# A four-layer routed feed-forward kernel on one core: packed one-hots, and the first layer's time mixing rearranged

## The chip, the cores and the metric

One core of one Trainium2 chip runs the whole program. Its engines are TensorE (PE in the profile), VectorE (DVE), ScalarE (ACT), GpSimd (POOL) and SyncE (SP, which here only starts transfers). The metric is the device time of one execution in microseconds (us), the median of the runs shown. The profiler records one execution; its times count from the start of its span.

## The reference

Four layers follow one another. Each mixes over time in both directions (two scans, a division, a sigmoid gate), routes each of 1,024 tokens to its top K experts, and adds the weighted outputs of these experts to x. The mixing is the same in each layer except for the weights `w` and `u`; the expert function differs.

```python
# x: 4 x 256 x 256; f = fside (4 x 256 x 256); cond: 4 x 64; per layer l: w, u (256)
tf    = sigmoid(sum(cond, -1))                       # one number per batch
decay = exp(-exp(w)) * (0.5 + 0.5 * tf)
ek, ekv = exp(min(f, 30)), exp(min(f, 30)) * f
nf, df  = scan over time of  a = a * decay + ekv,  b = b * decay + ek
nb, db  = the same scan, backwards
euk = exp(min(u + f, 30))
num = nf + nb - ekv + euk * f
den = df + db - ek + euk
r   = sigmoid(x) * (num / max(den, 1e-8)) * (0.8 + 0.2 * tf)

h      = rmsnorm(r)          # layers 0 and 1; 2 and 3 route on r itself
logits = h @ gate_w          # 1,024 x E;  E, K = 16, 4 | 8, 2 | 16, 2 | 8, 2
w_, idx = top_k(softmax(logits), K), normalized
y      = sum over the K experts of  w_ * down_e(act(up_e(h or r)))   # layers 2, 3: and a shared expert
x      = x + y               # layer 0: x + r + y
```

In layer 0 the expert has biases `b1` and `b2`, and its up half is used plus one.

## The kernel before

Tokens lie 128 to a tile, eight tiles (`NT`). Each engine runs its own instructions in the order in which `build` writes them, and semaphores tie the engines together; there is no scheduler. What stands earlier in an engine's code blocks what stands behind it.

*Time mixing.* Time lies along the free axis, channels on partitions. A layer has four pairs (`Pair(l, p)`: one half of the channels, two batches), and `pair_phase` cuts a pair's VectorE work into nine phases: 0 prepares exps and products (512 elements wide), 1 and 2 are the forward scans of the two batches, 3 and 4 the backward scans, 5 adds and clamps the denominator, 6 and 7 take its reciprocal, 8 multiplies, which gives g. ScalarE makes the exps (`exps`) and scales the forward scans for the way back (`weigh`). TensorE transposes g into PSUM (`transpose_pair`), ScalarE copies it to `g_sb` (`stage`), and VectorE multiplies it by the sigmoid of x (`make_r`). For layer 0 all this stands ahead of the first block. For layers 1 to 3 the phases are spread over the blocks of the layer before by the table `pair_steps`, and the exps come from DRAM: `exp_of` is filled by ScalarE in layer 0, behind the gates' exp, and SP writes it out (`exp_dram`) and loads it back (`load_made`, `load_exp`).

*Routing.* TensorE transposes r (`transpose_x`) and multiplies it by the gate weights (`logits`); VectorE takes maxima and their indices, a mask, and positions from matmuls with triangular ones. Each of the 1,024 K choices gets a slot, split into `lo` (slot mod 128) and `hi` (slot / 128). Rounds of `PAIRS = 8` choices make one-hots on VectorE: `hi_tok` (8 x R, times the token's number) and `lo_hot` (8 x 128, compared with `iota16`); a matmul of the two per choice adds up the map from slots to tokens (`map_ps`, then `idx_map`). There are four rounds in layer 0 (K is 4) and two in the others. Layer 0 then also makes `emap` (the expert of each block), adds r to x, and makes `sel`, which picks a bias row.

*Blocks.* A block is 128 slots of one expert. GpSimd gathers its rows by `idx_map` and scatters its output with addition (`gather`, `scatter`); TensorE transposes it (`transpose_in`), multiplies up (`up`), transposes the activation, multiplies down. Layers have 47, 23, 31 and 23 blocks; eight gathers are issued ahead. While TensorE would be idle, `keep_busy` gives it matmuls of `bias_hi` whose result nobody reads.

*Bias split.* `b1` and `b2` are split into three bf16 parts by seven GpSimd operations (lines 502 to 513), after they are loaded at the start.

TensorE's loop over blocks:

```python
for r in range(ly.nb + 3):
    ...
    if r + 1 < ly.nb:
        transpose_in(r + 1)
    if r < ly.nb:
        up(r, up_expert)
```

## Time and profile before

| | |
|---|---|
| median of 3 runs | 792.86 us (789.87 to 794.77) |
| profiled execution | 790.45 us, its span 788.7 us |
| busy: PE, DVE, ACT, POOL | 643.6, 407.2, 299.1, 358.8 us |
| share of PE on the chain that ended last | 35% |
| first gather of layer 0 issued | 95.31 us after the start |
| first expert matmul of layer 0 | 106.78 us after the start |

A line of a timeline is one instruction or several alike in a row: its start and duration in us, engine, source line, operation, what it writes and reads, how many; in brackets how long the engine was idle just before it, and what ended that. Line 1006 (`tt`) and line 578 (`keep_busy`) are helpers that many places call, so there the tiles tell which place it is.

### The profile page before, as it was taken

To read this page: it belongs to the slowest core of one execution; us is meant where nothing else is said; L and a number is where in the kernel's file an instruction comes from. 1 tells how busy PE (TensorE), PEld (TensorE's weight loads), DVE (VectorE), ACT (ScalarE), POOL (GpSimd) and SP (SyncE) were. 2 spreads that over 40 slices of the span, in tenths; PEclk is the share of its full clock that TensorE was granted. 3 is DMA by queue.
4 is the path that set the end of the run, shared out by engine and by line. 5 is a ranking of instruction groups with operands and counts; after the bars stand their busy time and mean duration, and the time that the engine had idled before them with its cause. 6 is when DMAs were issued, how large, how long until landed. Compare 5 with 4: busy or idle time off the path is not lost.

```text
span 788.7 us, 10868 instructions
## 1 busy us (share of the span) xinstructions
PE 643.6 (82%) x2684; PEld 391.3 (50%) x2705; DVE 407.2 (52%) x832; ACT 299.1 (38%) x780; POOL 358.8 (45%) x282
## 2 busy tenths in 40 slices
PE   0033669999999985889997987889999999999991
PEld 0032335656666642455555544555555656656660
DVE  6996937676777335567825455557044111212221
ACT  3324534555555431344435434445334222222220
POOL 4200136878877503267750416778504103444332
PEclk9999879999999998899999989999989999999996
DMA  7991664656655463588755457777495101323216
GB/s 264 433 298 47 237 211 68 162 122 144 133 123 116 89 217 86 115 254 236 207 67 200 117 159 189 167 198 160 58 411 165 47 20 30 54 41 48 41 21 186
DMA packets 65928, 117.23 MB, mean 149 GB/s; under 512 B 13248, under 2 KB 43424, under 8 KB 64720
## 3 DMA queue, kind: packets, MB, share of 16 engines
q1 hardware_dynamic: 42064, 83.18, 30.8%
q0 software_dynamic: 23808, 33.35, 24.3%
q8 instruction: 29, 0.48, 0.2%
q14 instruction: 27, 0.22, 0.1%
HBM read 80.63 MB, written 35.87 MB: 148 GB/s over the span
## 4 chain that ended last, share of the span: by engine, by line
PE 35%; DMA 9%; POOL 6%; issue 6%; DVE 3%; ACT 2%; SPq 1%; ACTq 0%; POOLq 0%; DVEq 0%
PE ps L731 15%; PE ps L754 7%; PE ps L615 5%; POOL acc_dram L536 4%; DMA xg<-xin_dram,idx_map 4%; DMA acc_dram<-yb,idx_map 3%; PE ps L632 3%; POOL xg L527 2%; DMA route<-acc_dram 2%; PE ps L712 2%; PE ps L742 2%; DVE route L1006 1%; PE ps L598 1%; SPq L396 1%; PE ps L624 1%
## 5 line engine op out<-in xcount | busy, mean ns | idle before, releaser
L536 POOL DMA_INDIRECT acc_dram<-yb,idx_map x124 | 204.1, 1646 | 207.6 <-ACT yb L969 163.8
L731 PE MATMUL ps<-arena,tT 128*128 x588 | 269.3, 589 | 0.6
L527 POOL DMA_INDIRECT xg<-xin_dram,idx_map x124 | 132.4, 1068 | 70.1 <-issue 34.4
L754 PE MATMUL ps<-arena,aT 128*128 (+1 forms) x588 | 154.8, 388 | 0.0
L731 PEld LDWEIGHTS ps<-arena,tT 128*128 128x128 f32 x588 | 109.8, 198 | 79.3 <-issue 71.1
L754 PEld LDWEIGHTS ps<-arena,aT 128*128 128x128 f32 (+1 forms) x588 | 100.5, 192 | 19.6 <-issue 11.3
L941 ACT ACTIVATE s<-ps 128x256 f32<-128x256 f32 (+2 forms) x124 | 50.3, 406 | 152.3 <-PE ps L731 152.3
L1006 DVE TENSOR_TENSOR act<-s,ps 128x176 f32<-128x176 f32 (+2 forms) x85 | 40.0, 471 | 120.7 <-ACT s L941 85.1
L969 ACT ACTIVATE yb<-ps,xg 128x256 f32<-128x256 f32 x124 | 58.8, 474 | 99.7 <-PE ps L754 92.9
L712 PE MATMUL ps<-ident,xg 128*128 128x128 f32 x248 | 51.7, 292 | 38.4 <-DMA xg<-xin_dram,idx_map 24.8
L742 PEld LDWEIGHTS ps<-ident,act 128*128 128x128 f32 (+1 forms) x294 | 39.1, 139 | 57.5 <-issue 52.3
L1271 DVE COPY aT<-ps 128x512 f32<-128x512 f32 x23 | 15.9, 692 | 93.9 <-PE ps L742 93.9
L712 PEld LDWEIGHTS ps<-ident,xg 128*128 128x128 f32 x248 | 32.1, 146 | 64.5 <-issue 29.4
L578 PE MATMUL ps<-bias_hi,ones 128*128 128x512 bf16 x243 | 59.7, 401 | 3.4 <-ACT yb L969 2.7
L742 PE MATMUL ps<-ident,act 128*128 128x128 f32 (+1 forms) x294 | 53.4, 277 | 0.0
L1259 DVE TENSOR_SCALAR act<-ps 128x256 f32<-128x256 f32 x47 | 20.0, 425 | 54.1 <-ACT s L941 54.0
L572 PE MATMUL ps<-ident,arena 128*128 128x128 f32 x16 | 4.5, 433 | 50.2 <-DVE arena L1052 50.2
L1006 DVE TENSOR_TENSOR route<-route 128x512 f32<-128x512 f32 (+1 forms) x52 | 41.1, 813 | 7.2 <-ACT route L808 4.6
L323 DVE TENSOR_TENSOR x_sb<-x_sb,route 128x512 f32<-128x512 f32 x16 | 10.9, 690 | 62.6 <-DMA route<-acc_dram 62.6
L615 PE MATMUL ps<-arena,route 128*128 128x512 f32 (+1 forms) x96 | 42.0, 576 | 1.5 <-ACT act L881 1.5
L578 PEld LDWEIGHTS ps<-bias_hi,ones 128*128 128x128 bf16 x253 | 25.5, 104 | 33.4 <-issue 6.5
L1046 DVE RECIPROCAL route<-route 128x256 f32<-128x256 f32 x24 | 41.9, 1746 | 0.1
(161 smaller groups left out, 710.2 us busy)
## 6 DMA issues: line engine op xcount, KB each, us to landing
arena<-in_w SPq DMA_DIRECT2D x18, 768.0 KB, 6.1
arena<-in_w SPq DMA_DIRECT2D x4, 3072.0 KB, 20.0
arena<-in_w SPq DMA_DIRECT2D x17, 480.0 KB, 6.8
route<-exp_dram SPq DMA_DIRECT2D x24, 256.0 KB, 4.8
arena<-in_w SPq DMA_DIRECT2D x1, 6144.0 KB, 20.7
xin_dram<-route SPq DMA_DIRECT2D x16, 256.0 KB, 2.5
exp_dram<-arena SPq DMA_DIRECT2D x4, 1024.0 KB, 7.0
acc_dram<-x_sb SPq DMA_DIRECT2D x4, 1024.0 KB, 4.9
```

Of the source, the lines that this page charges most:

```text
L527: pool.indirect_dma_start(out=xg[:, q, 0:ly.row], out_offset=None, in_=xin_dram[l], in_offset=bass.IndirectOffsetOnAxis(ap=idx_map[:, r:r ...
L536: pool.indirect_dma_start(out=acc_dram[l][q], out_offset=bass.IndirectOffsetOnAxis(ap=idx_map[:, r:r + 1].bitcast(U32), axis=0), in_=yb[:, ...
L578: pe.matmul(y_ps[1][:, 0:512], ones[:, :], bias_hi[:, 0:512], start=True, stop=True)
L615: mm = pe.matmul(to[:, 0:w], xT_tile(c, j), W[l][:, E, w1_at(c) + o:w1_at(c) + o + w], start=(c == 0), stop=(c == C - 1))
L712: mm = pe.transpose(tT_ps[:, c * P:(c + 1) * P], xg[:, g % RING, c * P:(c + 1) * P], ident[:, :])
L731: mm = pe.matmul(to[:, 0:w], tT[:, g % 2, c, :], W[l][:, bass.ds(e, 1), w1_at(c) + o:w1_at(c) + o + w].rearrange("p o n -> p (o n)"), star ...
L742: mm = pe.transpose(aT_ps[0:w, j * P:(j + 1) * P], act[:, g % 2, o:o + w], ident[:, :])
L754: mm = pe.matmul(y_ps[g % 2][:, 0:D], aT[0:w, g % 2, j, :], W[l][0:w, bass.ds(e, 1), w2_at(j):w2_at(j) + D].rearrange("p o n -> p (o n)"), ...
L941: sc.activation(s1[:, at:at + H], h_ps[h_bank(l, g)[0]][:, 0:H], [ACT.Sigmoid, ACT.Gelu, ACT.Silu, ACT.Silu][l], scale=(1.702 if l == 0 el ...
L969: sc.activation(yb[:, g % YRING, :], y_ps[g % 2][:, 0:D], ACT.Copy, scale=xg[:, g % RING, bass.ds(e + D, 1)]).then_inc(s_y, 1)
L1006: return ve.tensor_tensor(o, a, b, op)
L1046: mark = tick(ve.reciprocal(n_d[:, 1, k - 6, :], n_d[:, 1, k - 6, :]))
```

## The change

Six parts, all in `build`.

1. *One-hots as packed pairs.* `lo`, `hi` and the token numbers become 16-bit (`slot_h`), and so do the constants they are compared with (`iota2`, `iota_row2`, each number twice in a row). Two choices lie beside each other in the innermost place (`w=2`), so that all three operands of each operation are 16-bit with a step of one. TensorE reads every second element.
2. *The first layer's reciprocal.* ScalarE makes exp(-ln(den)) (`guess`); VectorE takes one Newton step in two 512-wide operations, whose result is minus the reciprocal, so that `tf_minus` takes the place of `tf_scale`. The other layers keep `reciprocal`.
3. *r from PSUM.* In the first layer VectorE multiplies the sigmoid by g where TensorE left it (`first_r`); `stage` and `make_r` are gone there.
4. *Bias split.* The additions go to VectorE, the casts to ScalarE, GpSimd has none of it.
5. *Kept exps.* `exp_of[0]` and `exp_of[1]` are made on ScalarE between the guesses, 2 and 3 where all four were; SP writes the first two ahead of the normalized rows. `k_all` is loaded ahead of the first layer's weights.
6. *Order.* In every layer the second block's transposes follow the first block's `up`, and SP's loads for the next layer wait until the second block is gathered. In the first layer `sel` comes ahead of x + r, and x + r waits for the first gather; TensorE transposes the last pair after the first half of r, twelve new matmuls (`keep_warm`) stand ahead of that, and `keep_warm` on `iota2` takes the place of `keep_busy`. In the second layer the squares stand partly among the copies.

```diff
@@ constants and GpSimd
-        lo_hot = route[:, 0:NT * D].bitcast(F16).rearrange("p (n s) -> p n s", s=P)
+        lo_hot = route[:, 0:NT * D].bitcast(F16).rearrange("p (m s w) -> p m s w", s=P, w=2)
-        zero = sb("zero", [P, D // 2])
+        zero = s1[:, 384:512]
+            pool.iota(iota2[:, :, :], pattern=[[1, P], [0, 2]], base=0, channel_multiplier=0, allow_small_or_imprecise_dtypes=True).then_inc(s_const, 1)
-            pool.tensor_scalar(bias_f[0:96, 256:512], bias_f[0:96, 256:512], 1.0, None, ALU.add).then_inc(s_split, 1)
-            pool.tensor_copy(bias_hi[:, :], bias_f).then_inc(s_split, 1)
...
@@ SP
+            def keep_exps(m):
+                sp.wait_ge(s_made, m + 1)
+                sp.dma_start(exp_dram[m].rearrange("p (q n) -> p q n", q=4), exp_of[m]).then_inc(s_kept, 16)
+
+            keep_exps(0)
+            keep_exps(1)
...
+                second = ly.first + 1
+                sp.wait_ge(s_gat[second % RING], (second // RING + 1) * 16)
                 load_made(Pair(l + 1, 0))
@@ TensorE
+            def keep_warm(n):
+                for _ in range(n):
+                    pe.matmul(y_ps[1][:, 0:2 * P], iota2[:, 0:P // 2, :].rearrange("p s w -> p (s w)"), iota2[:, :, :].rearrange("p s w -> p (s w)"), start=True, stop=True)
...
-                    transpose_pair(Pair(0, 0))
-                    transpose_pair(Pair(0, 1))
+                    for p in range(3):
+                        transpose_pair(Pair(0, p))
                     transpose_x(0)
                     transpose_x(1)
+                    keep_warm(12)
+                    transpose_pair(Pair(0, 3))
                     pe.wait_ge(s_const_dve, 1)
                     logits(0)
                     logits(1)
-                    transpose_pair(Pair(0, 2))
-                    transpose_pair(Pair(0, 3))
                     transpose_x(2)
                     transpose_x(3)
...
-                        mm = pe.matmul(map_ps[:, 0:R], lo_hot[:, n, :], hi_tok[:, n * R:(n + 1) * R], start=(n == 0), stop=(n == JK - 1))
+                        hi2 = hi_tok[:, n // 2 * 2 * R:(n // 2 + 1) * 2 * R].rearrange("p (r w) -> p r w", w=2)
+                        mm = pe.matmul(map_ps[:, 0:R], lo_hot[:, n // 2, :, n % 2], hi2[:, :, n % 2], start=(n == 0), stop=(n == JK - 1))
...
-                    if r + 1 < ly.nb:
+                    if 0 < r < ly.nb - 1:
                         transpose_in(r + 1)
                     if r < ly.nb:
                         up(r, up_expert)
+                    if r == 0:
+                        transpose_in(1)
@@ ScalarE
+            def guess(q):
+                sc.wait_ge(s_clamped, q.n + 1)
+                sc.activation(kv[0][q.p][:, 0, :, :], nd[0][q.p][:, 1, :, :], ACT.Ln).then_inc(s_log, 1)
+                sc.wait_ge(s_log, q.n + 1)
+                sc.activation(kv[0][q.p][:, 0, :, :], kv[0][q.p][:, 0, :, :], ACT.Exp, scale=-1.0).then_inc(s_guess, 1)
...
@@ VectorE
+                if k == 6 and q.l == 0:
+                    ve.wait_ge(s_guess, q.n + 1)
+                    link(tt(k_v[:, 1, :, :], n_d[:, 1, :, :], k_v[:, 0, :, :], ALU.mult))
+                    products[q.n] = tick(ve.scalar_tensor_tensor(n_d[:, 1, :, :], k_v[:, 1, :, :], 2.0, k_v[:, 0, :, :], ALU.subtract, ALU.mult))
...
+            def first_r(p):
+                q = Pair(0, p)
+                ve.wait_ge(s_sg, PARTS)
+                ve.wait_ge(s_gtr, p + 1)
+                at = (slice(None), slice(2 * q.batch, 2 * q.batch + 4), slice(q.chunk * P, (q.chunk + 1) * P))
+                tt(r_sb[at], sg[at], ps[2 + p % 2][:, :].rearrange("p (j q) -> p j q", j=4), ALU.mult).then_inc(s_gst, 1)
...
+                twos = lambda m, ns, n: wide(m[:, ns].rearrange("p (m w) -> p m w", w=2), 2, n)
-                    hi3 = hi_tok[:, n * R:(n + PAIRS) * R].rearrange("p (n r) -> p n r", r=R)
-                    mark = tick(tt(hi3, wide(hi[:, ns], 2, R), wide(iota_row[:, 0:R], 1, PAIRS), ALU.is_equal))
-                    tt(lo_hot[:, ns, :], wide(lo[:, ns], 2, P), wide(iota16[:, :], 1, PAIRS), ALU.is_equal)
+                    hi4 = hi_tok[:, n * R:(n + PAIRS) * R].rearrange("p (m r w) -> p m r w", r=R, w=2)
+                    mark = tick(tt(hi4, twos(hi, ns, R), wide(iota_row2[:, 0:R, :], 1, PAIRS // 2), ALU.is_equal))
+                    tt(lo_hot[:, n // 2:(n + PAIRS) // 2, :, :], twos(lo, ns, P), wide(iota2[:, :, :], 1, PAIRS // 2), ALU.is_equal)
...
+                if l == 0:
+                    ve.wait_ge(s_split, 5)
+                    tt(bias_rest[64:96, :], bias_rest[64:96, :], bias_mid, ALU.subtract).then_inc(s_split, 1)
...
                 if l == 0:
+                    ve.tensor_scalar(sel, wide(iota_row[:, 0:E0], 2, P), mod32[:, :], None, ALU.is_equal).then_inc(s_sel, 1)
+                    ve.wait_ge(s_gat[0], 16)
                     tt(x_sb[:, :, :], x_sb[:, :, :], r_sb, ALU.add).then_inc(s_xr0, 1)
-                    ve.tensor_scalar(sel, wide(iota_row[:, 0:E0], 2, P), mod32[:, :], None, ALU.is_equal).then_inc(s_sel, 1)
```

VectorE, first layer, before: from pair 0's backward scans to its g, and on into pair 2. In all rows `arena` holds the pairs' values.

```order
L1035 SCALAR_TENSOR_TENSOR arena<-decay,arena 128x255 x4
L1006 TENSOR_TENSOR arena<-arena 128x1024
L1043 TENSOR_SCALAR arena<-arena 128x512
L1046 RECIPROCAL arena<-arena 128x256 x2
L1052 SCALAR_TENSOR_TENSOR arena<-arena,tf_scale 128x256 x2
L1020 TENSOR_SCALAR arena<-arena 128x512
```

Pair 2 (L1020) begins when pair 0 is done.

The same place after: between the clamp (L1078) and the Newton step stand pair 2's phases 0 to 2 and the bias addition.

```order
L1078 TENSOR_SCALAR arena<-arena 128x512
L1055 TENSOR_SCALAR arena<-arena 128x512
L1056 TENSOR_SCALAR arena<-arena 128x512
L1041 TENSOR_TENSOR arena<-arena 128x512 x2
L1063 SCALAR_TENSOR_TENSOR arena<-decay,arena 128x256
L1064 SCALAR_TENSOR_TENSOR arena<-decay,arena 128x256
L1063 SCALAR_TENSOR_TENSOR arena<-decay,arena 128x256
L1064 SCALAR_TENSOR_TENSOR arena<-decay,arena 128x256
L1136 TENSOR_SCALAR act<-act 96x256
L1041 TENSOR_TENSOR arena<-arena 128x512
L1086 SCALAR_TENSOR_TENSOR arena<-arena 128x512
L1096 SCALAR_TENSOR_TENSOR arena<-arena,tf_minus 128x256 x2
```

So the work on pair 2 has moved from behind pair 0's g to ahead of it.

ScalarE, first layer, before: from the sigmoids (L808) to the first squares (L813).

```order
L808 ACT_TABLE_LOAD
L808 ACTIVATE route<-x_sb 128x512 x4
L804 ACTIVATE route<-ps 128x4x128
L793 ACTIVATE arena<-arena,gain 128x512 x2
L804 ACTIVATE route<-ps 128x4x128
L793 ACTIVATE arena<-arena,gain 128x512 x2
L813 ACTIVATE route,ms<-route 128x256 x4
```

The copies of g (L804) stand among the weighings of the forward scans (L793).

The same place after, from the sigmoids to the bias cast (L863); the second guess and four kept exps follow on it.

```order
L831 ACTIVATE route<-x_sb 128x512 x4
L801 ACTIVATE arena<-arena,gain 128x512 x2
L806 ACT_TABLE_LOAD
L806 ACTIVATE arena<-arena 128x512
L808 ACT_TABLE_LOAD
L808 ACTIVATE arena<-arena 128x512
L801 ACTIVATE arena<-arena,gain 128x512 x2
L863 ACTIVATE bias_hi<-act 128x768
```

The copies of g are gone, and the guess of pair 0, two table loads and two functions (L806, L808), and the cast of the bias have come in.

TensorE, first layer, before: the transposes of the pairs (L572) and of r (L590), and the logits (L598).

```order
L572 MATMUL ps<-ident,arena 128x128 x8
L590 MATMUL ps<-ident,route 128x128 x8
L598 MATMUL ps<-gw,route 128x16 x8
L572 MATMUL ps<-ident,arena 128x128 x8
L590 MATMUL ps<-ident,route 128x128 x8
L598 MATMUL ps<-gw,route 128x16 x8
```

Two pairs are taken through to their logits before the other two are transposed.

The same place after; L576 is `keep_warm`.

```order
L570 MATMUL ps<-ident,arena 128x128 x12
L593 MATMUL ps<-ident,route 128x128 x8
L576 MATMUL ps<-iota 128x256 x12
L570 MATMUL ps<-ident,arena 128x128 x4
L601 MATMUL ps<-gw,route 128x16 x8
L593 MATMUL ps<-ident,route 128x128 x8
L601 MATMUL ps<-gw,route 128x16 x8
```

The first half's logits have moved behind the last pair's transposes.

## Rows read from the trace of the kernel before

**Rows 1.** Busy us of each engine in a stretch, instructions, granted clock, DMA.
```profile
120.00:283.00 163.00, 159.15 (x669) 99.42 (x679) 103.96 (x199) 78.30 (x230) 120.11 (x86) 1.00 0.58 119
```

**Rows 2.** VectorE's timeline, first layer: start, us, line, tiles, count, [idle <-releaser].
```profile
16.86 2.05 DVE L1029 TENSOR_TENSOR_SCAN arena<-decay,arena 128x256 f32<-128x256 f32 x1
18.83 5.53 DVE L1035 TENSOR_TENSOR_SCAN arena<-decay,arena 128x255 f32<-128x255 f32 x4
...
30.31 0.42 DVE L1020 TENSOR_SCALAR arena<-arena 128x512 f32<-128x512 f32 x1
...
34.79 2.65 DVE L1035 TENSOR_TENSOR_SCAN arena<-decay,arena 128x255 f32<-128x255 f32 x4
...
39.19 3.36 DVE L1046 RECIPROCAL arena<-arena 128x256 f32<-128x256 f32 x2
...
75.79 0.29 DVE L1006 TENSOR_TENSOR xg<-ps,rstd 128x128 f32<-128x128 f32 x1 [1.33 <-PE ps L598]
```

**Rows 3.** GpSimd's timeline, first layer, first and last of seven bias-splitting operations.
```profile
13.87 1.25 POOL L502 TENSOR_SCALAR act<-act 96x256 f32<-96x256 f32 x1 [10.39 <-DMA act<-in_b]
...
22.73 1.10 POOL L513 CAST bias_hi<-aT 32x768 bf16<-32x768 f32 x1
```

**Rows 4.** ScalarE's timeline, first layer.
```profile
25.20 1.28 ACT L808 ACT_TABLE_LOAD   x1
26.49 2.19 ACT L808 ACTIVATE route<-x_sb 128x512 f32<-128x512 f32 x4
```

**Rows 5.** TensorE's timeline, first layer's transposes and logits.
```profile
67.33 1.13 PE L572 MATMUL ps<-ident,arena 128*128 128x128 f32 x4 [7.82 <-DVE arena L1052]
69.87 1.97 PE L590 MATMUL ps<-ident,route 128*128 128x128 f32 x8 [1.41 <-DVE route L1006]
72.09 3.59 PE L598 MATMUL ps<-gw,route 128*128 128x16 f32 x16 [0.25 <-ACT route L817]
```

**Rows 6.** TensorE's timeline, second layer's logits.
```profile
292.46 1.91 PE L598 MATMUL ps<-gw,route 128*128 128x8 f32 x16
```

**Rows 7.** VectorE's timeline, first layer's one-hots, first of four rounds.
```profile
86.23 1.22 DVE L1006 TENSOR_TENSOR route<-slot_f,iota 128x1024 f16<-128x1024 f32 x1
87.36 0.55 DVE L1006 TENSOR_TENSOR xg<-xg,slot_f 128x384 f16<-128x384 f16 x1
```

**Rows 8.** VectorE's timeline, behind the first layer's map.
```profile
97.17 2.27 DVE L1006 TENSOR_TENSOR x_sb<-x_sb,route 128x2048 f32<-128x2048 f32 x1
99.37 1.27 DVE L1233 TENSOR_SCALAR route<-iota_row,mod 128x2048 bf16<-128x2048 f32 x1
```

**Rows 9.** GpSimd's timeline, first layer's first three gathers.
```profile
95.31 1.66 POOL L527 DMA_INDIRECT xg<-xin_dram,idx_map  x1 [21.73 <-DVE idx_map L1220]
97.27 3.49 POOL L527 DMA_INDIRECT xg<-xin_dram,idx_map  x1 [0.30 <-issue]
101.07 0.95 POOL L527 DMA_INDIRECT xg<-xin_dram,idx_map  x1 [0.30 <-issue]
```

**Rows 10.** The first two gathers' tile, issue to landing in us.
```profile
DMA to landing us min/median/max: 3.9/6.5/9.0
```

**Rows 11.** TensorE's timeline, first blocks of the first layer.
```profile
100.85 0.41 PE L712 MATMUL ps<-ident,xg 128*128 128x128 f32 x2 [1.98 <-issue]
106.30 0.69 PE L712 MATMUL ps<-ident,xg 128*128 128x128 f32 x2 [5.03 <-DMA xg<-xin_dram,idx_map]
106.78 0.63 PE L726 MATMUL ps<-bias_hi,route 128*128 128x512 bf16 x1
```

**Rows 12.** VectorE's timeline, second layer's mean square.
```profile
296.54 0.17 DVE L1121 TENSOR_SCALAR ms<-ms 128x8 f32<-128x8 f32 x1 [1.23 <-ACT route L813]
```

**Rows 13.** TensorE's timeline, second block's transposes in the second layer.
```profile
315.46 0.69 PE L712 MATMUL ps<-ident,xg 128*128 128x128 f32 x2 [1.80 <-DMA xg<-xin_dram,idx_map]
```

**Rows 14.** Transfers issued from 84 to 112 us, KB each, median us to landing.
```profile
route<-exp_dram SPq DMA_DIRECT2D x3, 256.0 KB, 7.3
```

**Rows 15.** The chain that ended last, in the fourth layer's shared expert.
```profile
632.25 3.47 PE ps L632 x16
```

More of the change, by code:

```diff
@@ L562, in _ @@
         def _(pe):
[L563 removed]
+            pe.wait_ge(s_const, 12)
             def transpose_pair(q):
@@ L831, in _ @@
             exps(Pair(0, 3))
[L832 to L833 removed]
             for h in range(PARTS):
                 sigmoid(0, h)
[L836 to L841 removed]
+            for i in range(2):
+                weigh(Pair(0, 1), i)
+            guess(Pair(0, 0))
+            for i in range(2):
+                weigh(Pair(0, 2), i)
+            sc.wait_ge(s_split, 1)
+            sc.activation(bias_hi[:, :], bias_f, ACT.Copy).then_inc(s_split, 1)
+            guess(Pair(0, 1))
+            later_exps(0)
+            for i in range(2):
+                weigh(Pair(0, 3), i)
+            guess(Pair(0, 2))
+            later_exps(1)
+            guess(Pair(0, 3))
             squares(0, range(0, NT // 2))
@@ L859, in _ @@
                     sigmoid(l, 0)
-                    for h in range(1, PARTS):
-                        sigmoid(l, h)
-                        copy_xT(l, h - 1)
-                    copy_xT(l, PARTS - 1)
+                    sigmoid(l, 1)
+                    copy_xT(l, 0)
+                    if l == 1:
+                        squares(1, range(0, 2))
+                    sigmoid(l, 2)
+                    copy_xT(l, 1)
+                    sigmoid(l, 3)
+                    if l == 1:
+                        squares(1, range(2, 4))
+                    copy_xT(l, 2)
+                    copy_xT(l, 3)
                 if l == 1:
-                    squares(1, range(NT))
+                    squares(1, range(4, NT))
                 base = shared_base(l)
@@ L918, in _ @@
                 sc.wait_ge(s_emap, l + 1)
+                for m in range(LAYERS if l == 0 else 0):
+                    sc.wait_ge(s_zeroed[m], 16 * 4)
                 def copy_in(r):
```

168 lines of the change are left out of this document (84 added, 84 removed).

## The prediction

> **What bounds the kernel now.** I read four views in order: the busy time by stretch, to see which engine fills each stage; the timelines of the first layer, which show what each engine waits for; the same for the start of the second layer; and the chain that ended last, for the rest. In the block loop of the first layer TensorE is busy 159.15 of 163 us [rows 1], so whatever lets that loop begin earlier is kept there. Ahead of it lies a serial stretch. First VectorE works without a gap at the four pairs of the scan; two things in it stand out. Its scans at 16.86 and 18.83 take 2.05 and 5.53 us, while four such scans later take 2.65 [rows 2], and exactly there GpSimd splits the bias, from 13.87 to 23.83 [rows 3]. And each pair spends 3.36 us in two reciprocals [rows 2]. Then a chain hops from TensorE's transposes at 67.33 to the routing sums at 75.79 [rows 2, 5], VectorE's one-hots lead to the first gather at 95.31 [rows 9], and TensorE begins the first expert only at 106.78 [rows 11], 11.8 us after the map was done (95.0, the first gather less 0.3 of issue). In the fourth layer the chain that ended last runs through the shared expert on TensorE [rows 15], not through the routing.
>
> **VectorE's part of the first layer.** Bias split off GpSimd: the four scans cost 5.53 - 2.65 = 2.9 less and the one ahead of them 2.05 - 0.66 = 1.4 less: -4.3. Against it VectorE takes over the first addition, at most 0.4; its first subtraction comes behind the last g, the second behind the map. ScalarE takes the four casts. Reciprocals: 3.36 is replaced by two operations of 512 elements. From 1.22 us for 1,024 and 0.55 for 384 elements [rows 7] an element costs 1.05 ns and an operation 0.15, so 512 take 0.69 and a pair 1.4: 4 x (3.36 - 1.4) = -7.9.
>
> The price is on ScalarE: two table loads and two functions for each pair. A load takes 1.28 and a 512-wide function 0.55 (2.19 for four) [rows 4], so a guess takes 2 x 1.28 + 2 x 0.55 = 3.7. Between a pair's clamp and its Newton step VectorE now does other work: the next pair's preparation and forward scans, 34.79 - 30.31 = 4.5 us [rows 2], for pairs 0 and 1, with the bias addition beside pair 0; one r and two backward scans, 3.4, for pair 2; only two r and two small scalings, 1.6, for pair 3. The waits show why it is near: the load ahead of the logarithm has no wait of its own and can run before the clamp, which hides 1.28 and leaves 2.4. The first three guesses are then covered; the fourth stands behind four kept exps on ScalarE (about 2.4) and leaves VectorE waiting some 1.0 us. Three r now stand before that last g where two stood: +0.7; two small steps move behind it: -0.6. Sum: -4.3 + 0.4 - 7.9 + 1.0 + 0.7 - 0.6 = -10.7, so the last pair's g is ready at 67.3 - 10.7 = 56.6.
>
> A rule speaks against this. That table load ended at 26.48 and its sigmoid began at 26.49 [rows 4], so no more than 1.28 is paid. The Trainium skill, "ScalarE: Activation LUTs", section "What ACT_TABLE_LOAD costs", adds a drain of some 1.38 us to every switch, 2.66 in all. What a dearer switch would do is the second rival.
>
> **From the last g to the routing sums.** Before: 75.79 - 67.33 = 8.5 us. After, the copy of g out of PSUM is gone, and r is made from PSUM in one operation (0.69). But on TensorE the first half's logits now stand behind the last pair's transposes, so the path is 1.13 transposes, 3.59 logits, 1.97 transposes, 3.59 logits [rows 5] and some 0.3 of hops: 10.6, if TensorE goes on at the pace of this stretch. The second layer's sixteen logits take 1.91 [rows 6], half of that. If the twelve new matmuls ahead of the last pair bring that pace, TensorE needs 5.5, and the squares, the power on GpSimd and the root (4.7 behind r, as before) set the end at 6.5. The trace of before has no matmuls there, so it cannot say which; I take the middle, 8.6, and keep 6.5 and 10.6. Routing sums at 65.2 instead of 75.8: a gain of 10.6 (8.6 to 12.7).
>
> **One-hots.** A round is 1.22 + 2 x 0.55, in starts 2.07; four rounds stand between sums and map. No row shows a two-input operation with all its operands in 16 bits, so it is bounded by no gain and by half the elements: 0.69 and 0.35, in starts 1.14. VectorE does hand over more than one element per 1.05 ns where it may: 2,048 selectors take 1.27 [rows 8]. I take half: 4 x 0.93 = -3.7. The Trainium skill, "Vector Engine (DVE) Microarchitecture Reference", section 5.1, states two results a cycle for such operands, and by it the sum would be the same 3.7. Against that, its section 5.2 has a stream of single words that hop slow down, to 1.73 from 1.05 ns a column; by that some 1.3 of the 3.7 would be left. TensorE keeps pace: its filler in between has the same 12,800 columns. Two one-hot rounds of the second layer gain 1.5.
>
> **The first blocks.** Behind the map VectorE now does the last subtraction (768 elements, 0.95), the expert map as before (2.2) and the selectors (1.27) [rows 8], and only then x + r. TensorE needs the selectors: 4.4 us after the map, where before they came at 5.6. The first gather lands 3.9 after its issue begins [rows 10], some 0.9 later if the extra subtraction slows GpSimd as x + r slowed the second gather, 3.49 against 0.95 [rows 9]: 4.2 to 5.1. With 1.3 for transposes and copy the first expert begins 6.0 after the map. Before, it waited for block 1's gather, 5.03 us [rows 11]. That is 11.8 - 6.0 = 5.8 less. Given back: block 1's transposes now follow the first expert (0.6), and x + r, 2.27, holds up the third and fourth gather (0 to 2). I take -4.6, with ends 2.5 and 7 (the upper if TensorE is still at the higher clock).
>
> The waits that the change adds: x + r waits for the first gather, and behind it on VectorE stands only block 0's arithmetic, later anyway; the write of x + r, needed by the first scatter, starts some 7 us after the map (an estimate: the gather, then 2.27), while the first scatter comes a whole block later. SP's loads for the next layer wait for the second gather, also about 7 after the map; three of them are needed first, issued in some 2.5 and landing in 7.3 [rows 14], so 15 to 17 after the map. VectorE wants them at block 2, by estimate 17 after the map, so I cost this at nothing and keep 1 us in the range; behind a late one stand the arithmetic of that block and with it TensorE. Exps 0 and 1 go out ahead of the normalized rows on SP; ScalarE's share is costed above, and the rows have some 5 us in hand.
>
> **Second layer and later.** Squares among the copies take away 1.23 of waiting [rows 12], one-hots 1.5, the order of the first block some of the 1.80 us that TensorE waits there for the second gather [rows 13]. The filler matmuls hold back 0.4, and scatters bound the middle of that layer: -2.5, ends 0.5 and 4. Third and fourth: TensorE's shared expert is the chain [rows 15]; 0.
>
> **Sum.** 10.6 + 3.7 + 4.6 + 2.5 = 21.4. The profiled execution took 790.45 (span 788.7); the median of the runs is 2.4 above it. 790.45 - 21.4 = 769.0, on the median's scale 771. The ends of all terms: 15.3 and 27.4, so 777.5 and 765.4.
>
> **Rivals.** (1) The change does not do what it says, and the one-hots run at the old rate: 3.7 + 1.5 are missing, 776. For: the two values of a pair are read again and again, and no row shows such a form; against: 1.05 ns an element already holds for repeated operands [rows 7]. The slow hopping words of the Trainium skill, "Vector Engine (DVE) Microarchitecture Reference", section 5.2, would be part of this case. (2) A switch costs the load twice, 2 x 1.28. Then 4.9 of a guess lie behind the clamp, against 4.5, 4.5, 3.4 and 1.6 of cover; with what ScalarE does in between, VectorE waits about 0.4, 1.9, 1.5 and 3.6 in place of 1.0: 6.4 more, 777. Against it stands the sigmoid's start [rows 4]. The drain that the Trainium skill, "ScalarE: Activation LUTs", states would be this case. (3) The slow scans came from the loads, not from GpSimd, so the split moves and nothing is won: +4.3, 775. Against: the scans at 34.79 run at full pace while loads go on. (4) Slower than before: SP's held loads land late, at block 2 of the first layer and block 1 of the next two, where VectorE's queue stands on them. Each us late costs one, three times over, and it decides from 21.4 / 3 = 7.1 us late in each; at 8 it gives 771 + 24 = 795. For: there is hardly any slack. Against: the loads would have to take twice the 7.3 [rows 14].
>
> **How the numbers follow.** Forecast 0.70, (1) 0.12, (2) 0.08, (3) 0.07, (4) 0.03. The range goes from the forecast's fast end, less 1 for the spread of the runs, to just beyond (1) to (3): 764 to 779. Outside it are (4), two rivals together, and a rival with the forecast's slow end, together at most 2 in 10. A measurement here tells 1%, 7.9 us, from no change; faster by more has all of the forecast and of (1) to (3) but 0.02; within 1%, 0.03; slower 0.02.
>
> **What would show it.** VectorE's scans at 0.66 us throughout; Newton operations of 0.69 with a wait for ScalarE at the last pair alone; large one-hots at 0.69; routing sums near 65, the map near 80, the first expert at 86; a logits group of 16 at 1.9 or at 3.6; the second layer's map 2 us sooner after its sums. The forecast is wrong if VectorE waits for each guess, if the one-hots keep 1.22, or if TensorE idles among the first ten blocks.

## The result and the profile after

The changed kernel took 769.3 us in the median of its runs (763.3 to 779.2), the kernel before 791.4 beside it; the ratio is 0.971, 95% interval 0.966 to 0.976. Measured twice more beside the kernel before, it came to 0.968 (0.962 to 0.974) and 0.967 (0.962 to 0.972). The forecast was 771 in a range of 764 to 779. The profiled execution took 771.85 (span 770.1), so against the 790.45 of before it gained 18.6, not the 21.4 of the sum. One execution doesn't say much about single microseconds, though: executions of either kernel lie some 1% apart, with the granted clock. So I took one further profile of the kernel before and two of the changed one, and cut all five into stages. Each number is a difference of two rows' times, in us.

| stage | before, 2 profiles | changed, 3 profiles | gain of means | forecast |
|---|---|---|---|---|
| start to routing sums, first layer | 75.8, 76.1 | 61.8, 61.7, 62.9 | 13.8 | 10.6 |
| routing sums to map done | 19.2, 19.2 | 15.3, 15.3, 15.3 | 3.9 | 3.7 |
| map to first scatter | 25.5, 25.3 | 23.9, 24.7, 23.9 | 1.2 | 4.6 |
| first to last scatter, first layer | 155.1, 154.9 | 156.1, 156.1, 156.6 | -1.3 | 0 |
| last scatter to the second map | 32.4, 33.1 | 33.8, 32.7, 29.9 | 0.6 | 2.5 with the next |
| second map to its first scatter | 25.0, 24.8 | 22.5, 21.6, 19.8 | 3.6 | |
| that scatter to the end of the span | 455.7, 459.7 | 456.7, 457.1, 457.4 | 0.6 | 0 |

The sum of the gains of means is 22.4. The total of the forecast held, but three of its terms did not: the routing sums came sooner than was forecast, the first blocks gained nothing that lasts, and the start of the second layer, with SP's held loads, gained more than was given to it.

VectorE in the first layer of the changed kernel, against [rows 2, 7, 8] (start, us, line, operation, count, idle before):

```profile
17.00 2.65 DVE L1070 TENSOR_TENSOR_SCAN arena<-decay,arena 128x255 f32<-128x255 f32 x4
...
25.93 0.68 DVE L1041 TENSOR_TENSOR arena<-arena 128x512 f32<-128x512 f32 x1
26.65 0.69 DVE L1086 SCALAR_TENSOR_TENSOR arena<-arena 128x512 f32<-128x512 f32 x1
...
53.20 0.69 DVE L1041 TENSOR_TENSOR arena<-arena 128x512 f32<-128x512 f32 x1 [1.17 <-ACT arena L808]
...
61.82 0.29 DVE L1041 TENSOR_TENSOR xg<-ps,rstd 128x128 f32<-128x128 f32 x1
...
72.05 0.68 DVE L1041 TENSOR_TENSOR route<-slot_h,iota 128x1024 f16<-128x1024 f16 x1
72.65 0.35 DVE L1041 TENSOR_TENSOR xg<-xg,slot_h 128x384 f16<-128x384 f16 x1
...
76.89 0.27 DVE L1280 TENSOR_SCALAR idx_map<-ps,spare 128x48 int32<-128x48 f32 x1 [0.47 <-PE ps L693]
...
80.61 1.27 DVE L1295 TENSOR_SCALAR route<-iota_row,mod 128x2048 bf16<-128x2048 f32 x1
81.81 2.27 DVE L1041 TENSOR_TENSOR x_sb<-x_sb,route 128x2048 f32<-128x2048 f32 x1
```

The four scans that took 5.53 take 2.65; the Newton operations take 0.68 and 0.69; only the last pair waits for a guess, 1.17 where 1.0 was worked out; a large one-hot takes 0.68, a small one 0.35, and the map waits 0.47 for TensorE.

ScalarE's timeline, the first guess's second half, against [rows 4]:

```profile
22.41 1.28 ACT L808 ACT_TABLE_LOAD   x1
23.71 0.63 ACT L808 ACTIVATE arena<-arena 128x512 f32<-128x512 f32 x1
```

The function begins 0.02 us behind its table load, as in [rows 4], and this load stands right behind the logarithm (21.77 to 22.40). The Trainium skill, "ScalarE: Activation LUTs", section "What ACT_TABLE_LOAD costs", states a drain of 1.38 us on top of 1.28; in these rows no more than 1.28 is paid.

TensorE's timeline around the first layer's logits and first blocks, against [rows 5, 11]:

```profile
52.97 2.77 PE L576 MATMUL ps<-iota 128*128 128x256 f16 x12
55.59 0.75 PE L570 MATMUL ps<-ident,arena 128*128 128x128 f32 x4
56.17 1.86 PE L601 MATMUL ps<-gw,route 128*128 128x16 f32 x16
57.88 1.07 PE L593 MATMUL ps<-ident,route 128*128 128x128 f32 x8
59.41 1.96 PE L601 MATMUL ps<-gw,route 128*128 128x16 f32 x16 [0.45 <-ACT route L840]
...
82.12 0.41 PE L718 MATMUL ps<-ident,xg 128*128 128x128 f32 x2 [2.65 <-issue]
83.83 3.16 PE L737 MATMUL ps<-arena,tT 128*128 x4 [1.30 <-ACT tT L965]
86.83 0.38 PE L718 MATMUL ps<-ident,xg 128*128 128x128 f32 x2
90.03 0.69 PE L718 MATMUL ps<-ident,xg 128*128 128x128 f32 x2 [2.82 <-DMA xg<-xin_dram,idx_map]
90.51 0.63 PE L732 MATMUL ps<-bias_hi,route 128*128 128x512 bf16 x1
90.94 3.02 PE L737 MATMUL ps<-arena,tT 128*128 x4
```

The logits took 1.86 and 1.96 instead of 3.59. The first expert began where it was expected, some 6.3 us after the map (its weights' matmuls 6.7 after, less 0.4 for the bias). But the second expert (from 90.51) stands behind block 2's transposes, and these waited 2.82 for the third gather. GpSimd's timeline, against [rows 9], says why:

```profile
77.47 1.74 POOL L525 DMA_INDIRECT xg<-xin_dram,idx_map  x1 [16.56 <-DVE idx_map L1280]
79.52 0.97 POOL L525 DMA_INDIRECT xg<-xin_dram,idx_map  x1 [0.30 <-issue]
80.79 4.12 POOL L525 DMA_INDIRECT xg<-xin_dram,idx_map  x1 [0.30 <-issue]
85.21 0.95 POOL L525 DMA_INDIRECT xg<-xin_dram,idx_map  x1 [0.30 <-issue]
```

Before, the second issue was held (3.49), now the third (4.12), from just behind the start of the selectors (80.61) to 0.8 after the end of x + r (84.08).

### The profile page after: what moved, and what is told of

Same layout as the page of the kernel before. It is cut to its first block, busy times and chain, and to the rows that moved or that the text cites. A ratio compares the mean times of both kernels' runs of the same rounds, so it can differ in the third digit from the quotient of the medians.

```text
span 770.1 us, 10987 instructions
## 1 busy us (share of the span) xinstructions
PE 644.4 (84%) x2734; PEld 395.8 (51%) x2754; DVE 388.2 (50%) x836; ACT 314.0 (41%) x795; POOL 351.6 (46%) x276
## 3 DMA queue, kind: packets, MB, share of 16 engines
q0 software_dynamic: 23808, 33.35, 25.3%
## 4 chain that ended last, share of the span: by engine, by line
PE 54%; DMA 15%; DVE 13%; issue 7%; POOL 6%; ACT 3%; SPq 1%; ACTq 0%; POOLq 0%; DVEq 0%
PE ps L737 23%; PE ps L760 11%; DMA acc_dram<-yb,idx_map 6%; DMA xg<-xin_dram,idx_map 6%; PE ps L618 5%; POOL acc_dram L534 4%; PE ps L635 3%; PE ps L718 3%; PE ps L748 3%; DMA route<-acc_dram 2%; POOL xg L525 2%; DVE arena L1041 2%; PE ps L601 2%; PE ps L581 1%; DVE arena L1070 1%
## 5 line engine op out<-in xcount | busy, mean ns | idle before, releaser
L737 PE MATMUL ps<-arena,tT 128*128 x588 | 266.6, 584 | 3.9 <-ACT tT L962 2.0
L525 POOL DMA_INDIRECT xg<-xin_dram,idx_map x124 | 132.6, 1070 | 64.7 <-issue 34.7
L760 PEld LDWEIGHTS ps<-arena,aT 128*128 128x128 f32 (+1 forms) x588 | 100.9, 193 | 19.4 <-issue 11.2
L1335 DVE COPY aT<-ps 128x512 f32<-128x512 f32 x23 | 15.9, 692 | 93.9 <-PE ps L748 93.9
L581 PE MATMUL ps<-bias_hi,ones 128*128 128x512 bf16 x208 | 52.2, 405 | 3.1 <-ACT yb L1004 2.5
L962 ACT ACTIVATE tT<-ps 128x256 f32<-128x256 f32 x77 | 28.9, 375 | 34.3 <-PE ps L718 34.1
L330 DVE TENSOR_TENSOR x_sb<-x_sb,route 128x512 f32<-128x512 f32 x16 | 11.0, 691 | 61.6 <-DMA route<-acc_dram 61.4
L1041 DVE TENSOR_TENSOR route<-route 128x512 f32<-128x512 f32 (+1 forms) x48 | 38.5, 822 | 5.5 <-ACT route L831 4.8
```

The source lines that it names most:

```text
L525: pool.indirect_dma_start(out=xg[:, q, 0:ly.row], out_offset=None, in_=xin_dram[l], in_offset=bass.IndirectOffsetOnAxis(ap=idx_map[:, r:r ...
L581: pe.matmul(y_ps[1][:, 0:512], ones[:, :], bias_hi[:, 0:512], start=True, stop=True)
L737: mm = pe.matmul(to[:, 0:w], tT[:, g % 2, c, :], W[l][:, bass.ds(e, 1), w1_at(c) + o:w1_at(c) + o + w].rearrange("p o n -> p (o n)"), star ...
L760: mm = pe.matmul(y_ps[g % 2][:, 0:D], aT[0:w, g % 2, j, :], W[l][0:w, bass.ds(e, 1), w2_at(j):w2_at(j) + D].rearrange("p o n -> p (o n)"), ...
L1041: return ve.tensor_tensor(o, a, b, op)
```

## The experiments

The ratios against the kernel before have intervals of about 1% to either side, so single terms of a few us are read from stages of the profiles. The totals of the first four below, 0.970, 0.976, 0.975 and 0.975 of the kernel before, can't be told from the changed kernel's 0.971. The next three ran once each, at 772.2, 781.2 and 771.1 us; what is read from them rests on one execution. Unless said otherwise, each kernel is the changed one with one thing different, and a stage is compared with the table above.

**One-hots without pairs.** The layouts of before, all operands in 16 bits:

```diff
-hi4 = hi_tok[...].rearrange("p (m r w) -> p m r w", r=R, w=2)
-tt(lo_hot[...], twos(lo, ns, P), wide(iota2[:, :, :], 1, PAIRS // 2), ALU.is_equal)
+hi3 = hi_tok[...].rearrange("p (n r) -> p n r", r=R)
+tt(lo_hot[:, ns, :], wide(lo[:, ns], 2, P), wide(iota16[:, :], 1, PAIRS), ALU.is_equal)
```

> The changed kernel with the one-hots back in their unpaired layout, while every operand stays in 16 bits: each value stands alone and is repeated over the inner axis. Theory A (the pair is what lets VectorE take two elements at a time): the operation of 1,024 elements takes about 1.2 us again instead of 0.68, that of 384 about 0.55 instead of 0.35, and from routing sums to map there are 19 us instead of 15.3; the time rises by 3.8 us in the first layer and 1.5 in the second. Rival B (16-bit operands alone do it, the pairing adds nothing): 0.68 and 15.3, no change.

VectorE's timeline in that kernel, first round:

```profile
71.80 0.55 DVE L1042 TENSOR_TENSOR xg<-slot_h,iota_row 128x384 f16<-128x384 f16 x1
72.26 1.22 DVE L1042 TENSOR_TENSOR route<-slot_h,iota 128x1024 f16<-128x1024 f16 x1
```

Theory A: 1.22 and 0.55, and 19.2 us from sums to map, 3.9 more. 16-bit operands alone bring nothing. The Trainium skill, "Vector Engine (DVE) Microarchitecture Reference", section 5.1, names the condition: two results a cycle want every operand to be 2 bytes wide and to step by one element in the innermost dimension. The unpaired form repeats one value there, a step of 0, and the trace agrees with the rule in both forms. In the second layer the expected 1.5 did not show in full: from last scatter to map 29.95, as in the changed kernel with the same logits times (29.9), and from VectorE's copy of the logits to the map 12.4 against 11.2 to 12.1 in three profiles with pairs. There the pairs were ready earlier, but the 25 filler matmuls were not done: the map waited 0.79 to 1.66 for TensorE, here 0.46.

**No matmuls ahead of the last pair.**

```diff
-                    keep_warm(12)
```

> The changed kernel without the twelve matmuls ahead of the last pair's transposes in the first layer; nothing else differs, and they compute nothing. Theory A (they bring TensorE's faster pace to that stretch): the groups of sixteen logits take 3.6 us instead of 1.9, the transposes 1.13 and 1.97 instead of 0.75 and 1.07, and the routing sums come at 66 instead of 61.8, late by TensorE and no longer by the root. Rival B (the pace comes from the third pair's transposes and the first half's, which now stand nearer): 1.9 stays, sums at 61.8.

TensorE's timeline:

```profile
55.36 1.13 PE L570 MATMUL ps<-ident,arena 128*128 128x128 f32 x4 [2.41 <-DVE arena L1095]
56.28 3.43 PE L601 MATMUL ps<-gw,route 128*128 128x16 f32 x16
59.55 1.95 PE L593 MATMUL ps<-ident,route 128*128 128x128 f32 x8
61.34 3.59 PE L601 MATMUL ps<-gw,route 128*128 128x16 f32 x16
```

Theory A: the logits and the transposes of r take nearly twice as long, those of the last pair 1.13 instead of 0.75, and the sums came at 65.0, 3.2 later (expected 66). The granted clock reads 1.00 from 49 to 65 us, as it does in the changed kernel from 44 to 62; what differs is that TensorE stood idle 2.41 us here and worked there.

**Reciprocals on VectorE.**

```diff
-                    ve.wait_ge(s_guess, q.n + 1)
-                    link(tt(k_v[:, 1, ...], n_d[:, 1, ...], k_v[:, 0, ...], ALU.mult))
-                    products[q.n] = tick(ve.scalar_tensor_tensor(..., 2.0, ..., ALU.subtract, ALU.mult))
+                    ve.wait_ge(s_v, products[q.n])
+                    mark = tick(ve.reciprocal(n_d[:, 1, k - 6, :], n_d[:, 1, k - 6, :]))
```

> The changed kernel with VectorE's reciprocals in the first layer in place of ScalarE's guesses and the Newton steps; orders, one-hots and bias split stay. Theory A (the Newton steps save the difference of the operations): two reciprocals of 1.7 us for each pair in place of two operations of 0.69, so 4 x 2.0 - 1.2 (the one wait for a guess) = 6.9 us later: last pair's g at 62.4 instead of 55.5, routing sums at 68.7 instead of 61.8. Rival B (most of the earlier g comes from the split and from the new order of the phases): less than 3 us later.

Theory A: the last g at 61.9 instead of 55.5, the sums at 68.2 instead of 61.8, 6.3 later.

**Bias split on GpSimd.**

```diff
+            pool.tensor_scalar(bias_f[0:96, 256:512], bias_f[0:96, 256:512], 1.0, None, ALU.add)
+            pool.tensor_copy(bias_hi[:, :], bias_f)
+            pool.tensor_tensor(bias_rest, bias_f, bias_hi[:, :], ALU.subtract)
...
```

> The changed kernel with the bias split back on GpSimd, all seven operations; ScalarE's four casts, VectorE's addition and its two subtractions are gone. Theory A (GpSimd's work is what slowed VectorE's scans): scans beside it take 1.4 to 2 us instead of 0.66, 4.3 us in all, less 0.4 for the addition, so the last g comes at 59.4 instead of 55.5; the subtraction ahead of the last r (0.95) is gone too, so the routing sums come 2.9 later, at 64.7. Rival B (the loads slowed them): scans stay at 0.66, the sums come at 61.8 or up to 0.9 sooner.

VectorE's timeline:

```profile
17.53 6.35 DVE L1079 TENSOR_TENSOR_SCAN arena<-decay,arena 128x255 f32<-128x255 f32 x4
23.91 1.66 DVE L1050 TENSOR_TENSOR arena<-arena 128x1024 f32<-128x1024 f32 x1
```

Theory A: while the same loads go on, the scans slow to 6.35 and the addition behind them from 1.23 to 1.66; the last g comes 4.5 later, at 60.0. The sums came at 66.3, not 64.7: I had counted the subtraction ahead of the last r (0.95) as part of the path. It is not, since in the changed kernel it ends at 56.40 and r begins at 56.45, behind TensorE's transposes (55.59 and 0.75). A rule of the Trainium skill bears on it, "SBUF — State Buffer", section "SBUF: two separate sides": a VectorE operation with two SBUF inputs and a GpSimd one that reads SBUF lock a port pair against each other, and the one that starts first keeps it for its whole instruction. The trace agrees: the first of the four scans starts at 17.53, 0.39 behind a GpSimd operation of 1.90, and takes 2.06, so it ends 0.55 behind that operation; without GpSimd's work a scan takes 0.66.

**x + r in VectorE's waits.**

```diff
-                    ve.wait_ge(s_gat[0], 16)
-                    tt(x_sb[:, :, :], x_sb[:, :, :], r_sb, ALU.add).then_inc(s_xr0, 1)
+            first_r(2)
+            x_plus_r(0)
...
+            link(ve.tensor_copy(mod32[:, :], row32))
+            x_plus_r(1)
```

> The changed kernel with x + r taken from behind the first layer's map: it is done in two halves of 1,024 elements, one where VectorE waits 1.17 us for the last guess, one where it waits 1.32 for the squares. Theory A (behind the map it holds up GpSimd's third issue, and with it TensorE's second block): that issue takes 2 us or less instead of 4.12 (the selectors still stand beside it), block 2's transposes no longer wait 2.82 us, and the first scatter comes 21.1 us after the map instead of 23.9; routing sums stay within 0.3 of 61.8. Rival B (the third gather is late by its own transfer): its landing and the 23.9 stay.

One after the other, GpSimd's third issue, SP's write of x + r and TensorE's first transposes in that kernel:

```profile
80.61 1.91 POOL L525 DMA_INDIRECT xg<-xin_dram,idx_map  x1 [0.30 <-issue]
```
```profile
73.70 0.92 SPq L448 DMA_DIRECT2D acc_dram<-x_sb  x1
```
```profile
83.22 0.66 PE L718 MATMUL ps<-ident,xg 128*128 128x128 f32 x2 [3.94 <-DMA xg<-xin_dram,idx_map]
```

Theory A in its mechanism: the third issue falls from 4.12 to 1.91 and the wait for the third gather is gone, at no cost to the sums (61.6). In its size not: the first scatter comes at 22.5, not 21.1. The write of x + r now goes out at 73.7, and from 78 to 82 us the transfers' share is 0.99 where it was 0.45; the first gather's transposes begin 5.9 after its issue instead of 4.7.

**The old order of the first block.**

```diff
-                    if 0 < r < ly.nb - 1:
+                    if r < ly.nb - 1:
                         transpose_in(r + 1)
...
-                    if r == 0:
-                        transpose_in(1)
```

> The changed kernel with block 1's transposes ahead of block 0's expert again, as before. Theory A (with earlier gathers the order matters little, since block 2's transposes and the third gather stand in front of the second expert either way): first expert at most 1.5 us later, first scatter within 0.6 of 23.9 after the map. Rival B (the order brings what the prediction gave it, most of 4.6): first expert 3 to 5 us later, and the first scatter at 27 to 29 after the map.

Block 2's transposes in that kernel, whose map was done at 78.39:

```profile
91.22 0.69 PE L718 MATMUL ps<-ident,xg 128*128 128x128 f32 x2 [2.04 <-DMA xg<-xin_dram,idx_map]
```

Theory A in its mechanism: the first expert's weights' matmuls began 7.2 after the map instead of 6.5 to 6.7, and block 2's transposes, which stand ahead of the second expert in either order, 12.8 after it, as in the changed kernel (12.9). Up to there the order brings nothing. The first scatter came 25.3 after the map, 0.5 to 1.4 later and not within 0.6; behind those transposes the second and third expert took 3.62 and 2.29 here, 3.02 and 1.88 in the changed kernel's first profile, so most of that is TensorE's pace. In the second layer the old order costs nothing: its first scatter came 21.7 after the map, inside the changed kernel's 19.8 to 22.5. So there the gain of 3.6 us must have another source.

**Loads not held.**

```diff
-                second = ly.first + 1
-                sp.wait_ge(s_gat[second % RING], (second // RING + 1) * 16)
```

> The changed kernel without the wait of SP's loads for the second gather: they may start at the expert map again, in every layer. Theory A (in the second layer it is this hold, not the order of the first block, that lets the gathers land earlier): there the loads go out 1.3 us after the map instead of 4.7 to 5.1, the first gather lands 5.0 after the map instead of 3.7 to 4.0, the first expert begins at 6.0 or later instead of 4.7 to 5.0, and the second gather lands at 7.5, so that the first scatter comes 23.5 to 25 after the map instead of 19.8 to 22.5. Rival B (the order of the first block did it): 4.7 to 5.0 stays and the first scatter comes at 19.8 to 22.5. In the first layer both expect nothing, since the loads stand behind the write of x + r there.

Behind the second layer's map, at 290.86 in that kernel, SP's first load, then TensorE's first transposes and expert:

```profile
292.18 0.35 SPq L335 DMA_DIRECT2D route<-in_fsideT  x1
```
```profile
296.02 0.66 PE L716 MATMUL ps<-ident,xg 128*128 128x128 f32 x2 [2.59 <-DMA xg<-xin_dram,idx_map]
297.29 3.77 PE L735 MATMUL ps<-arena,tT 128*128 x4 [0.62 <-ACT tT L960]
```

The same two views of the changed kernel, with its map at 290.95:

```profile
295.79 0.35 SPq L335 DMA_DIRECT2D route<-in_fsideT  x1
```
```profile
294.63 0.41 PE L718 MATMUL ps<-ident,xg 128*128 128x128 f32 x2 [1.11 <-DMA xg<-xin_dram,idx_map]
295.66 1.98 PE L737 MATMUL ps<-arena,tT 128*128 x4 [0.62 <-ACT tT L962]
```

Theory A: with the loads at 1.3 instead of 4.8 after the map, the first gather's transposes begin at 5.2 instead of 3.7, the first expert at 6.4 instead of 4.7, and the first scatter comes at 25.2, as in the kernel before. So what the prediction costed at nothing is a gain there. Its size is not settled by this one execution: of the 2.7 to 5.4 by which the first scatter is later, 1.5 is the gather, and much of the rest is TensorE's pace. The first expert took 3.77 and the fourth 3.23, at granted clocks of 0.50 and 0.58; in the changed kernel's three profiles they took 1.98 to 3.33 and 1.97 to 3.62, and no profile there was slow in both. Whether the later gather brings the slower pace is open.

**Both kernels again.**

> The kernel before once more, for a second profile of its later layers. Theory A (TensorE's granted clock at the second layer's logits falls in some executions of either kernel): last scatter of the first layer to second map 32.4 us if the logits take 1.9, about 36 if they take 3.4. Rival B (only the changed kernel meets the fall there): 32.4 with 1.9 again; one profile can only speak for A, not settle B.

> The changed kernel again, beside the one before it, to see what of its later layers is the kernel's and what the execution's. Theory A (what fell short behind the first layer is TensorE's granted clock at the second layer's logits, which differs from execution to execution): up to the first layer's map within 0.3 of 77.2; the stretch from the first layer's last scatter to the second layer's map either 33.8 again or 30 to 31, with logits of 1.9 in the latter case. Rival B (the change itself lengthens that stretch): 33 to 34 whatever the logits take.

> The changed kernel once more, beside the version with the held write and with the same runs of the kernel before. Routing sums at 61.7 to 63.1 (the later if TensorE's second group of first-layer logits meets a lower granted clock), map 15.3 behind them, first scatter 23.9 to 25 behind the map, third issue 4.12 us. Theory A of that version has it 0.5% above the version's time; its rival B within 0.2%.

VectorE's copy of the second layer's logits, first of the changed kernel with the stretch of 32.7 us, then with that of 29.9:

```profile
279.73 0.23 DVE L1208 COPY xg<-ps 128x64 f32<-128x64 f32 x1 [7.05 <-PE ps L601]
```
```profile
276.51 0.22 DVE L1208 COPY xg<-ps 128x64 f32<-128x64 f32 x1 [2.97 <-PE ps L601]
```

And TensorE there, busy time of each engine, instructions, granted clock, DMA share, GB/s, the same two in that order:

```profile
272.00:276.00 4.00, 4.00 (x19) 3.53 (x19) 0.68 (x1) 1.34 (x5) 0.00 (x0) 0.50 0.73 258
```
```profile
272.00:276.00 4.00, 4.00 (x37) 3.67 (x36) 1.42 (x3) 3.34 (x12) 0.00 (x0) 1.00 0.53 182
```

In one the granted clock is 0.50, the lower level of 1.2 GHz, sixteen logits take 3.42 and VectorE waits 7.05 for them; in the other it is back at 1.00 and they take 1.91. The kernel before meets both too: 1.91 in its first profile and 3.42 in its second, where the stretch took 33.1 instead of 32.4, not the 36 expected (the layer's first sum came 1.7 sooner behind the last scatter there). Over all twelve profiles of the changed kernel and its versions, the stretch is 32.3 to 33.8 where the logits take 3.42 and 28.4 to 30.3 where they take 1.91. So Theory A holds for the stretch. What the first profile of the changed kernel seemed to lose there was mostly the clock. The runs don't settle what makes the fall: ahead of it TensorE had been busy with filler and then waited for r in both cases.

**Versions meant to be faster.** The first has x + r in the waits, more filler behind the first map and less ahead of the second; the second has x + r in the waits, its write held, and less filler:

```diff
-                    keep_warm(24)
+                    keep_warm(40)
...
-                    keep_busy(25)
+                    keep_busy(19)
...
+                    sp.wait_ge(s_gat[1], 16)
```

The longer filler (40) is in the first version alone, SP's added wait ahead of the write in the second alone.

> The changed kernel with x + r in the two waits, 40 filler matmuls instead of 24 behind the first layer's map, and 19 instead of 25 ahead of the second layer's. Theory A (held gather, slow pace at the first experts, and filler that outlasts the shorter one-hots): first expert's four matmuls at 1.9 instead of 3.16 us, first scatter 19.5 to 20.5 us after the map instead of 23.9; the second layer's map waits 0.5 us for TensorE instead of 1.7; 5.0 us in all, 0.6% less than the changed kernel. Rival B (scatters and transfers take these gains back in the block loops): scatters of the first layer end no earlier against the map than 180.0, and the time stays.

> The changed kernel with x + r in the two waits, its write to memory held until the second gather has landed, and 19 instead of 25 filler matmuls ahead of the second layer's map. Theory A (the held third issue, and, once that is cured, the write of x + r beside the first gather): first gather lands 4.7 us after its issue as in the changed kernel, third issue 2 us or less, no wait for the third gather, first scatter 21.0 to 21.8 us after the map instead of 23.9 and 24.7, and the second layer's map waits 0.5 for TensorE: about 4 us less than the changed kernel in all. Rival B (the third gather gets slower as the write then falls on it): first scatter at 22.5 or later, as with the early write.

TensorE's first two experts in the first version, then in the second:

```profile
86.02 2.99 PE L737 MATMUL ps<-arena,tT 128*128 x4 [1.12 <-ACT tT L965]
...
90.72 1.88 PE L737 MATMUL ps<-arena,tT 128*128 x4
```
```profile
84.06 3.62 PE L738 MATMUL ps<-arena,tT 128*128 x4
...
89.79 3.44 PE L738 MATMUL ps<-arena,tT 128*128 x4
```

The shorter filler did what was expected of it in the first version, whose second-layer logits took 1.91: the second map waits 0.46 for TensorE, where with 25 filler matmuls and the same logits it waits 0.79 to 1.66, and the stretch ahead of that map is the shortest seen, 28.4. The second version's 0.46 shows nothing, since its logits took 3.42, and with these the changed kernel's second profile has 0.46 too. The held write did what was expected: transposes 4.6 after the first issue, a third issue of 1.91 and no wait for the third gather. But the first expert stayed slow in both, and in the second version the second one too, so the first scatters came at 21.4 and 23.0, not at 19.5 to 20.5 and 21.0 to 21.8; by its number the second version falls to rival B, by its rows to the pace. In the first version the longer filler did not bring the first expert's 1.9, but its rival B is out for the first layer: the last scatter came 176.4 after the map, not at 180.0 or later. Neither is shown to beat the changed kernel. The first came to 0.963 (0.957 to 0.969) of the kernel before against 0.968 (0.962 to 0.974) beside it, the second to 0.972 (0.966 to 0.977) against 0.967 (0.962 to 0.972).

## Why the prediction was right, and where it was not

**VectorE's part.** Last g at 55.5, forecast 56.6. Each sub-term was tried alone: the split 4.5 (forecast 4.3 less 0.4), the Newton steps 6.3 (forecast 7.9 less 1.0). Rivals (2) and (3) are out: a switch costs one load, and the scans slow with GpSimd's work.

**Last g to routing sums.** 6.3, the fast end; the middle, 8.6, was taken. Without the twelve matmuls it is 9.7, near the slow end of 10.6. With them it is 6.3 or, where the clock falls during the second group of logits, 7.4 to 7.8. So a choice between two ends was made by splitting, though the row of the second layer's logits [rows 6] was the one that a stretch filled with matmuls resembles. With the 1.1 of VectorE's part that makes the term 13.8 instead of 10.6.

**One-hots.** 3.9 against 3.7 in the first layer; rival (1) is out. Of the 1.5 in the second layer only 0.3 to 1.1 showed; the filler, to which the prediction gave 0.4, took the rest.

**First blocks: the step that failed.** The prediction had "-4.6, with ends 2.5 and 7"; measured, 1.2 at the first scatter and nothing at the last. The beginning was right (first expert 6.3 after the map, forecast 6.0), and one reason for the loss was in the text, x + r "holds up the third and fourth gather (0 to 2)". It was sized as an issue's delay and not followed to the second expert, which stands behind block 2's transposes: 3.2 of held issue, 2.82 of wait. So where the first expert came 5.5 sooner behind the map, the second came only 2.7 sooner, 13.4 after it instead of 16.1. The other reason is the pace, which the prediction had only as what might make its upper end. Before, the second expert took 1.88, with a granted clock of 0.99 from 111.4 to 113.3; in the changed kernel it took 3.02, with 0.61 from 90.9 to 93.9:

```profile
111.46 1.88 PE L731 MATMUL ps<-arena,tT 128*128 x4
```

The two versions without the held issue bear this out. In both the second expert begins some 12 after the map. In the first it runs at a granted clock of 1.00, and the first scatter comes 4.0 sooner behind the map than in the kernel before; in the second it runs at 0.54, and that gain is 2.4. What lowers the clock there is open. TensorE idle among the first ten blocks, which the prediction named as a sign of being wrong, was there.

Of the 1.2 that was left, 1.3 went at the end of the layer. There the scatter before the last waits longer for an earlier one to land; the first row is of the changed kernel, the second of the kernel before:

```profile
255.29 1.55 POOL L534 DMA_INDIRECT acc_dram<-yb,idx_map  x1 [1.71 <-DMA acc_dram<-yb,idx_map]
```
```profile
273.70 1.55 POOL L536 DMA_INDIRECT acc_dram<-yb,idx_map  x1 [0.65 <-DMA acc_dram<-yb,idx_map]
```

Among the changed kernel and its versions only the one with the longer filler had as little, 0.55; the one without the twelve matmuls had 0.60, but then 1.51 ahead of the last scatter. What shifts the landing is open.

**Held loads.** "I cost this at nothing" was wrong in sign: no load is late (VectorE's only waits for transfers behind the first map are at the layers' sums, as before), so rival (4) is out, and the gathers of the second layer land sooner, since the loads stay out of their way (the first one's transposes at 3.7 instead of 5.2 after the map). In the kernel before, the loads go out 1.3 after that map, the first gather's transposes begin at 5.0 and block 1's, ahead of the first expert then, wait another 1.80 for the second gather [rows 13]; this was put down to the order. Loads not held bring back 25.2 from map to first scatter, in part by TensorE's pace; the old order does not. So the second layer gained 4.2 on the mean (0.6 and 3.6) where 2.5 was forecast. Squares no longer make VectorE wait [rows 12]; its wait for TensorE's logits (2.92 before) stays, 2.97 where they take 1.91.

**Later layers.** 0.6 on the mean, inside the 4 us between the two profiles of before; the forecast of 0 stands.

The total came out because the misses went both ways: 3.2 more at the sums and 1.7 more in the second layer against 4.7 less at the first blocks (1.2 and -1.3 for 4.6). All three lie outside the ends that the prediction gave them, 8.6 to 12.7, 0.5 to 4 and 2.5 to 7. That the sum fell so near the forecast was luck. That the kernel is faster was not, since the routing sums and the one-hots were gained by the mechanisms that were forecast.

## What to carry to other kernels

When an operation is moved to make room for one gather, ask which gather it holds up next, and whose turn on TensorE's queue stands behind that one. A wait that keeps loads back can be a gain: look whether they share their time with the transfer that the stage waits for. Where a run ends on TensorE, a microsecond won on another engine counts only at the pace that TensorE then has, so compare stages over several profiles before a small change is called faster.

## What the runs showed of the hardware that was not expected

With a granted clock of 1.00 throughout, sixteen logits took 3.43 us after an idle 2.41 us and 1.86 after twelve matmuls: a full granted clock does not yet mean the fast pace. A GpSimd issue of 0.95 us became 4.12 beside two VectorE operations of 1.27 and 2.27, and 1.91 beside the first of them alone. And eight table switches of 1.28 us each on ScalarE, none with a drain behind it, were hidden but for one wait of 1.17.
